# First and masked layers of a four-layer residual kernel: a unit's high-part products first, then its low-part products, each with its own wait

### Which function is being tuned?

```python
def reference(x, ids0, ids1, coeff, ids3, mask, w0, W1, b1, A1, B1, W2, b2, W3, b3, A3, B3):
    # layer 0: the "first" layer, a matrix per batch
    x = x + einsum('bsi,boi->bso', x, w0[ids0])
    # layer 1: shared matrix and low-rank pair
    x = x + einsum('bti,oi->bto', x, W1) + b1 + 2.0 * (x @ A1[ids1]) @ B1[ids1]
    # layer 2: the "masked" layer
    sign = (2 * mask - 1).astype(float32)
    x = x + einsum('bsi,oi->bso', x, W2) + b2 + einsum('bsi,bio->bso', x, sign) * coeff[:, None, None]
    # layer 3: shared matrix and low-rank pair
    x = x + einsum('bsd,od->bso', x, W3) + b3 + lora(x, A3[ids3], B3[ids3])
    return x
```

### What does the change do?

In the first layer a unit's eight products with the high part of the weights (512 columns each) are issued first, after a wait for `hi_ready`, and then its eight products with the low part (256 columns each), after a wait for `split_ready`. The first two units do this for each of their halves, with `part_hi` and `part_split` for the first half. In the masked layer a unit's sixteen products with the high part come first, after `hi_ready`, and then its eight with the low part, after `split_ready`. Waits for activations stand before the high products. The products, their operands, banks and number stay the same; only their order within a unit (a half unit for the first two) and the waits change.

```diff
@@ -1234,12 +1234,39 @@
                 nc.tensor.matmul(dst, lhs_hi, moving_lo, start=False, stop=False, skip_group_check=more)
                 return nc.tensor.matmul(dst, lhs_lo, moving_hi, start=False, stop=stop, skip_group_check=more)
 
-            def two(dst, u, col, moving, moving_hi, start, stop):
-
-                lhs_hi = hi_slot(u)[:, col * P:(col + 1) * P]
-                lhs_lo = lo_slot(u)[:, col * P:(col + 1) * P]
-                nc.tensor.matmul(dst, lhs_hi, moving, start=start, stop=False)
-                return nc.tensor.matmul(dst[:, 0:TOKENS], lhs_lo, moving_hi, start=False, stop=stop)
+            def high(g, i, ks):
+
+                t, b = own_at(g, 0, i)
+                j, o = 1 - t // OT, t % OT
+                u = unit(g, 0, i)
+                if u < IN_PARTS and ks[0] < HT:
+                    pe.wait_ge(part_hi, u + 1)
+                else:
+                    pe.wait_ge(hi_ready, split_units(g, 0, i))
+                for k in ks:
+                    if g == o == 0 and j == 1:
+                        pe.wait_ge(first_split, KT * b + k + 1)
+                    elif o == 0 and b == 0:
+                        pe.wait_ge(x_split, TILES * g + tile_at(j, k) + 1 - OT)
+                    nc.tensor.matmul(banks[2 * (t % 4) + b][:, :], hi_slot(u)[:, k * P:(k + 1) * P],
+                                     both_parts(SLOTS[g, 0][k // HT + 1, j + 1], k % HT, b),
+                                     start=k == 0, stop=False)
+
+            def low(g, i, ks):
+
+                t, b = own_at(g, 0, i)
+                j = 1 - t // OT
+                u = unit(g, 0, i)
+                if u < IN_PARTS and ks[0] < HT:
+                    pe.wait_ge(part_split, u + 1)
+                else:
+                    pe.wait_ge(split_ready, split_units(g, 0, i))
+                for k in ks:
+                    last = nc.tensor.matmul(banks[2 * (t % 4) + b][:, 0:TOKENS], lo_slot(u)[:, k * P:(k + 1) * P],
+                                            part(SLOTS[g, 0][k // HT + 1, j + 1], k % HT, 0)[:, b, :],
+                                            start=False, stop=k == KT - 1)
+                if ks[-1] == KT - 1:
+                    last.then_inc(units_done, 1)
 
             def unit_ready(g, layer, i):
                 u = unit(g, layer, i)
@@ -1248,6 +1275,8 @@
                     pe.wait_ge(hi_loaded[u % HI], 16 * hi_loads(u))
                 else:
                     pe.wait_ge(split_ready, split_units(g, layer, i))
+
+            halves = (list(range(HT)), list(range(HT, KT)))
 
             def own_layer(g, layer):
                 for i in range(OWN):
@@ -1264,30 +1293,33 @@
                         for m in (0, 1):
                             pe.wait_ge(sum_done, sum_at(g - 1, 3, (1, 2) if t < 2 else (2, 1), 2 * (t % 2) + m))
                     u = unit(g, layer, i)
-                    if u >= IN_PARTS:
-                        unit_ready(g, layer, i)
+                    if layer == 0:
+                        for ks in halves if u < IN_PARTS else (halves[0] + halves[1],):
+                            high(g, i, ks)
+                            low(g, i, ks)
+                        continue
+
+                    pe.wait_ge(hi_ready, split_units(g, layer, i))
                     ks = list(range(KT))
-                    if layer == 2 and o == 0:
+                    if o == 0:
                         ks = [HT + m for m in M_ORDER] + M_ORDER if j == 1 else M_ORDER + [HT + m for m in M_ORDER]
                     for n, k in enumerate(ks):
-                        if u < IN_PARTS and n % HT == 0:
-                            pe.wait_ge(split_ready if n else part_split, u + 1)
-                        if g == layer == o == 0 and j == 1:
-                            pe.wait_ge(first_split, KT * b + k + 1)
-                        elif o == 0 and b == 0:
-                            if layer == 0:
-                                pe.wait_ge(x_split, TILES * g + tile_at(j, k) + 1 - OT)
-                            else:
-                                c = (k // HT + 1, j + 1)
-                                pe.wait_ge(c_split, 4 * HT * g + HT * FINISHED.index(c) + M_AT[k % HT] + 1)
+                        if o == 0 and b == 0:
+                            c = (k // HT + 1, j + 1)
+                            pe.wait_ge(c_split, 4 * HT * g + HT * FINISHED.index(c) + M_AT[k % HT] + 1)
                         s = SLOTS[g, layer][k // HT + 1, j + 1]
-                        if layer == 0:
-                            last = two(banks[2 * (t % 4) + b], u, k, both_parts(s, k % HT, b),
-                                       part(s, k % HT, 0)[:, b, :], n == 0, n == KT - 1)
-                        else:
-                            last = three(own_bank(t)[:, b * TOKENS:(b + 1) * TOKENS], u, (k - o) % KT,
-                                         part(s, k % HT, 0)[:, b, :], part(s, k % HT, 1)[:, b, :],
-                                         n == 0, n == KT - 1)
+                        for h in range(2):
+                            col = (k - o) % KT
+                            nc.tensor.matmul(own_bank(t)[:, b * TOKENS:(b + 1) * TOKENS],
+                                             hi_slot(u)[:, col * P:(col + 1) * P], part(s, k % HT, h)[:, b, :],
+                                             start=n == h == 0, stop=False)
+                    pe.wait_ge(split_ready, split_units(g, layer, i))
+                    for n, k in enumerate(ks):
+                        s = SLOTS[g, layer][k // HT + 1, j + 1]
+                        col = (k - o) % KT
+                        last = nc.tensor.matmul(own_bank(t)[:, b * TOKENS:(b + 1) * TOKENS],
+                                                lo_slot(u)[:, col * P:(col + 1) * P], part(s, k % HT, 0)[:, b, :],
+                                                start=False, stop=n == KT - 1)
                     last.then_inc(units_done, 1)
 
             def product(g, layer, name, m, dst, operand, start, stop):
```

### What did one profiled run look like?

How to read it: one execution, slowest core, us unless ns; L and a number is a source line. 1 busy time by engine, 2 the same in 40 slices (tenths; PEclk the granted TensorE clock), 3 DMA queues, 4 the chain that set the end, 5 groups by cost and what they waited for, 6 DMA issues and landing times.

```text
span 731.3 us, 11138 instructions
## 1 busy us (share of the span) xinstructions
PE 722.1 (99%) x4299; PEld 640.4 (88%) x4299; DVE 537.0 (73%) x613; ACT 404.1 (55%) x512; POOL 112.3 (15%) x213
## 2 busy tenths in 40 slices
PE   7899999999999999999999999999999999999998
PEld 6788888888999999888888888888889999988886
DVE  4999789958899997993867887581289799658022
ACT  4666446445689896545344553433359799553210
POOL 4003011131111201140340050000001121001010
PEclk9999999999999999999999999999999999999999
DMA  8897989498589879689997689935537988764532
GB/s 302 278 353 215 380 329 406 161 372 301 178 299 354 286 250 362 244 300 405 410 395 251 222 283 391 378 115 200 198 120 259 322 317 277 264 217 173 190 137 106
DMA packets 62103, 201.11 MB, mean 275 GB/s; under 512 B 8210, under 2 KB 15122, under 8 KB 62050
## 3 DMA queue, kind: packets, MB, share of 16 engines
q1 hardware_dynamic: 42882, 131.35, 50.6%
q0 software_dynamic: 18592, 68.51, 26.0%
q10 hardware_dynamic: 576, 0.52, 0.2%
HBM read 153.70 MB, written 46.66 MB: 274 GB/s over the span
## 4 chain that ended last, share of the span: by engine, by line
PE 97%; DMA 2%; SPq 0%; DVE 0%; ACT 0%; issue 0%; POOL 0%
PE bank_pair L1234 22%; PE bank_pair L1233 22%; PE bank_pair L1235 22%; PE bank_pair L1241 16%; PE bank_pair L1242 8%; PE bank_pair L1312 4%; PE bank_pair L1319 2%; DMA val<-x_dram 1%; DMA w_lo_f<-w_dram 1%; DVE w_lo L882 0%; ACT w_hi L607 0%; SPq L437 0%; ACT act L607 0%; POOL val L557 0%; SPq L346 0%
## 5 line engine op out<-in xcount | busy, mean ns | idle before, releaser
L1233 PE MATMUL bank_pair<-act,w_hi 128*128 128x256 f32 (+1 forms) x960 | 319.7, 333 | 0.0
L1234 PE MATMUL bank_pair<-act,w_hi 128*128 128x256 f32 (+1 forms) x960 | 319.7, 333 | 0.0
L1235 PE MATMUL bank_pair<-act,w_lo 128*128 128x256 f32 (+1 forms) x960 | 319.2, 333 | 0.0
L882 DVE TENSOR_TENSOR w_lo<-w_lo_f,w_hi 128x1024 fp32r<-128x1024 f32 x146 | 177.9, 1220 | 43.8 <-ACT w_hi L607 43.4
L607 ACT ACTIVATE w_hi<-w_lo_f 128x1024 fp32r<-128x1024 f32 (+1 forms) x150 | 155.5, 1041 | 90.6 <-DMA w_lo_f<-w_dram 35.6
L1235 PEld LDWEIGHTS bank_pair<-act,w_lo 128*128 128x128 f32 x960 | 182.4, 190 | 17.8
L1233 PEld LDWEIGHTS bank_pair<-act,w_hi 128*128 128x128 f32 x960 | 182.4, 190 | 16.6
L1234 PEld LDWEIGHTS bank_pair<-act,w_hi 128*128 128x128 f32 x960 | 182.5, 190 | 16.0
L1241 PE MATMUL bank_pair<-act,w_hi 128*128 128x512 f32 x512 | 182.8, 402 | 3.9 <-DVE w_lo L966 2.0
L1242 PE MATMUL bank_pair<-act,w_lo 128*128 128x256 f32 x512 | 144.4, 282 | 0.0
L1241 PEld LDWEIGHTS bank_pair<-act,w_hi 128*128 128x128 f32 x512 | 96.9, 189 | 29.0 <-DVE w_lo L966 2.5
(11 more groups left out here) (50 smaller groups left out, 398.8 us busy)
## 6 DMA issues: line engine op xcount, KB each, us to landing
w_lo_f<-w_dram SPq DMA_DIRECT2D x90, 512.0 KB, 6.2
w_lo_f<-mask_dram SPq DMA_DIRECT2D x64, 512.0 KB, 4.7
kept_hi<-w_hi POOLq DMA_DIRECT2D x28, 512.0 KB, 6.4
kept_lo<-w_lo POOLq DMA_DIRECT2D x28, 512.0 KB, 7.7
aux<-w_dram POOLq DMA_DIRECT2D x32, 448.0 KB, 5.4
w_lo<-kept_lo SPq DMA_DIRECT2D x28, 512.0 KB, 3.8
w_hi<-kept_hi SPq DMA_DIRECT2D x28, 512.0 KB, 4.7
kept_b<-lora_b POOLq DMA_DIRECT2D x32, 256.0 KB, 9.6
```

Source lines behind the costliest of these rows:

```text
L882: tt(lo_slot(u), src, hi_slot(u).bitcast(F32), ALU.subtract).then_inc(split_ready, 1)
L1233: nc.tensor.matmul(dst, lhs_hi, moving_hi, start=start, stop=False, skip_group_check=more)
L1234: nc.tensor.matmul(dst, lhs_hi, moving_lo, start=False, stop=False, skip_group_check=more)
L1235: return nc.tensor.matmul(dst, lhs_lo, moving_hi, start=False, stop=stop, skip_group_check=more)
```

### What were the times without the change?

| | |
|---|---|
| median of three runs | 735.04 us |
| profiled execution | 733.04 us, its span 731.3 us |
| mean granted TensorE clock | 0.998 |
| TensorE busy | 722.1 us (99%) |
| VectorE busy | 537.0 us (73%) |
| ScalarE busy | 404.1 us (55%) |
| chain that ended last | TensorE 97%, DMA 2% |
| products of the first layers (lines 1241, 1242) | 512 of 512 columns, 512 of 256 columns |
| products of the masked layers (lines 1233 to 1235) | 3 x 512 of 256 columns |

### What was predicted before the run?

The prediction took TensorE to bound the kernel from about 20 us on. Its terms, -0.4 for the start, -0.6 for the rate and +0.3 for waits, summed to -0.7 us, so 734.3 us, range 730.8 to 737.6.

### Did it help?

The edit hardly moved the run time (-0.27%).

The kernel after the change takes 733.11 us, the median of 22 runs (730.75 to 736.61), beside 735.31 us for 22 runs of the kernel before (732.88 to 739.01). The ratio is 0.9973 with a 95% interval of 0.9961 to 0.9986: a small gain of about 2.0 us, well inside half a per cent. The profiled execution takes 732.59 us, its span is 730.8 us.

The account below looks back on a forecast made before the run.

Parts of the forecast that it names:

- The earlier start on high parts: At the fourth unit, high products start at 19.4 instead of 20.7 us but stop for activations: about 0.4 us won.
- The rate of products in runs: First layer: a pair falls from 0.352 to 0.340 us when split in runs; 0.6 us credited.
- the whole 6 us: First layer: saving over 512 pairs at 0.340 instead of 0.352 us, before any discount.
- the tenth: Share of the 6 us credited, 0.6 us, because the shared layer's stretch has half the DMA load.
- The added waits: A further, nearly always satisfied wait in each of 128 units: a few ns each, 0.3 us lost in all.
- The rival: Each added wait drains the pipeline some 40 ns in 128 units: 740 us; chance of slower 0.12.
- The masked layers: Their 256-column products stay at 0.120 us in another order; nothing expected.
- No change of over half a per cent: Whole kernel: 734.3 us, counted as the same, chance 0.68; faster 0.20, slower 0.12.

### Why the forecast held, and which of its steps missed

**Main cause.** The kernel became 0.27% faster (ratio 0.9973, 0.9961 to 0.9986). What the traces show of this is that in the first layers TensorE gets through the same products faster when it does eight of 512 columns in a row and then eight of 256, instead of one of each in turn. In the second group of batches a steady unit takes 2.793 us instead of 2.827, and the first layer 89.39 us instead of 90.45, 1.06 us less. With the order alone changed, behind the old single wait, it took the same 89.39 us; in all four traces that keep the old order and all of its products there, it took 90.45. In runs of four a unit took 2.807 us.

That accounts for about half of the 2.0 us. In the first group the same 33 ns over 28 steady units would be 0.9 us more (an estimate), but there it isn't shown as a gain of the kernel. In the two profiled executions the first group's first layer ended 0.3 us later after the change than before, and with the order alone it ended later still. The times can't part the causes: with the order alone the kernel took 734.40 us (ratio 0.9993, 0.9971 to 1.0015), which allows the whole gain and none. 60 units at 33 ns would come to 2.0 us, the size of the measured gain, but no run shows that all of it comes from there.

Nor is the old order always the slower one. In an execution of the kernel with only the masked layers changed, the first group's first layer ran in turns at 2.773 us a unit, 347 ns a pair, and the second group's at 2.827. So the new order replaces a rhythm that varies, mostly 353 ns a pair, by a steady 349. What sets the rhythm in turns stays open. The starts in the traces show where the nanoseconds go (mean distance to the next start):

| products | ns to the next start |
|---|---|
| in turns: 512 columns, then 256, in most traces | 236 and 117 |
| in turns, first group with only the masked layers changed | 230 and 117 |
| run of eight of 512, by position | 233, 236, 228, 232, 231, 227, 227, 227 |
| run of eight of 256, by position | 113, 119, then 120 six times |
| masked layers, 256 only, any order | 120 |
| low-rank products, 256 columns, weights of 32 columns | 114 |

A product of 512 columns needs 227 ns in a long run and, in the slower rhythm, 236 ns on average in turns. In a run it comes down to 227 only after about five of its kind. The neighbouring product of 256 columns is at 117 ns in turns and near 119 ns in a run. In sum 353 ns fall to 349 for a pair. That is as far as the runs show it. It isn't simply the passage from short to long products that costs this, as the 230 ns in turns has that passage in every pair. The low-rank products' row is the chain's `113.98 7.27 PE bank_pair L1312 x64`, whose weights have 32 columns instead of 128; so the spacing differed with the weights loaded. The Trainium skill, "TensorE: Matmul & The Clock Gate", section "Back-to-back issue gap", says that the spacing of matmuls in a real kernel is set by both the weight load and the matmul; the 120 beside 114 ns here agrees. By its formula for an isolated matmul, N / 2.4 + 2.5 ns, the spacing would be 109 and 216 ns, an estimate; the trace has 120 and 227, and the measurement decides.

**The earlier start on high parts: 0.4 us forecast, hidden by the clock in the trace.** The forecast followed the fourth unit: high products from the end of its high part on, a stop at the fifth of them for activations, and so only 0.4 us at the fifth unit. The steps of this are in the trace after, the high products at 19.83 instead of 20.72 us and the stop until 21.43. But the fifth unit began 1.3 us later, at 24.95 us instead of 23.63, because the half-clock stretch of 3.41 us now fell from 21.5 us on, where it costs 1.7 us, and before from 9.1 us on. Less those 1.7 us the fifth unit would begin at about 23.25 us (an estimate), 0.4 us sooner, as forecast. The clock of this stretch stood nowhere in the sum. With the change in the first four units alone the kernel took 734.28 us (ratio 0.9987, 0.9969 to 1.0005), and its fifth unit began at 24.34 us. So whether the start wins or loses anything on average isn't settled. It has no part in the 1.06 us of the second group, as the trace with the order alone has them whole.

**The rate of products in runs: 0.6 us forecast, 1.06 us measured in one of the two groups.** This is the term that was mis-sized: it was set at 0.6 us for both groups together. The forecast found 6 us from the means of the other layers' stretches, and then credited a tenth of it, with less DMA load in the shared layer as the reason. Both halves were wrong. The 0.220 us read for a product of 512 columns came from 91 products in 20 us, among which some of 256 columns (six, after the change) stand; the starts show 0.227. And the load of the DMA was no cause: the shared layers start such products 227 ns apart throughout, with the DMA at 0.5 and at 0.9 of its time (128 to 148 us and 300 to 360 us before the change). With 0.227 and 0.120 the same sum gives 353 - 347 = 6 ns a pair, 3 us over 512 pairs. From that the slow first products of each run are to be taken, which leaves about 2 us if all 64 units were in the slower rhythm before. That the sum came near the result is luck: with the whole 6 us in it, it would have been 728.9 us, outside the range, and the tenth rested on the DMA load, which had no part.

**The added waits: 0.3 us forecast as a loss, none measured.** The rival, a wait that drains the pipeline for 40 ns, is shown wrong: the masked layers got two waits a unit in place of one, and took 92.16 us with and without them, in both groups and with the masked layers' change alone (735.02 us, ratio 0.9999). In the first layer a unit took 2.793 us with the single old wait and with the two new ones, and the product behind a new unit's wait starts 120 ns after the low one before it, like any other.

**The masked layers: nothing forecast, nothing measured.** Every product there has 256 columns, and 120 ns lie between two starts in either order.

**Where part of the gain can go again.** In group 2 all of it came through, 1.06 us. In group 1 VectorE and the DMA follow close behind. The first unit of the second half needs its last activation split by VectorE, which ran without a pause from 50 to 61 us. Before, that split ended at 59.6 us and TensorE asked for it at 60.1. In the new order the high products ask for it 0.8 us sooner in a unit. With the order alone, the split ended at 60.7 us and TensorE stood still for 1.3 us; after the full change TensorE was late enough by its start not to wait. Further on, low-rank products wait behind a VectorE pass held by a weight's landing: 0.5 us after the change, 1.2 with the order alone, but also 0.8 with only the masked layers changed, where TensorE reached the shared layer 1.1 us later than before the change. So this wait goes by when the weight lands, and not only by how early TensorE is. With two low products left out of 28 units in group 1, 6.6 us for TensorE, the kernel gained 3.6 us (ratio 0.9951, 0.9929 to 0.9973); with 7.5 us taken in group 2 it gained 3.0 us (0.9959, 0.9929 to 0.9990), part of the rest lost to the lower clock. So a gain of TensorE in group 1 can be lost in part even when it is small, depending on the execution, and one of several microseconds is lost in part in either group.

**No change of over half a per cent, 734.3 us, range 730.8 to 737.6.** All three held. The forecast gain of 0.7 us was short of the 2.0 measured; the term for the rate is short of what one group alone showed, and where the rest comes from isn't shown.

### What carries over to other kernels?

Where TensorE is busy throughout and products of two lengths alternate, try those of one length in long runs. Size the gain from distances between starts at full clock, in more than one execution (here 349 ns a pair in runs against 353 in most stretches in turns, but 347 in one), and not from the mean of a stretch that mixes shapes. A wait that is already satisfied costs nothing that the trace shows. Before counting a gain of the busiest engine in full, look how close the next engine's hand-overs are: here one of them had 0.5 us to spare.

### What did the runs show of the hardware?

In the traces TensorE fell to 1.2 GHz for 3.41 us once or twice, in one for 6.83 us at a stretch (from 19.8 us on, with only the masked layers changed), each time near an idle spell of about 2 us or more, but not behind each one: before the change it fell at 9.1 us, after an idle spell that ended at 8.55 us, and not after the one that ended at 20.72 us. Where such a stretch falls decides what it costs. Of 35 runs of the kernel before, 18 with a mean granted clock of 0.998 (one stretch, as in the traces with that clock) took 734.4 us on average and 13 with 0.995 (twice that length) took 736.1, a difference of 1.6 us, half a stretch. Of the 22 runs after the change, the 16 at 0.997 or 0.998 averaged 733.1 us and the 4 at 0.995 averaged 735.2. At like clocks the change is thus worth 1.3 and 0.9 us, somewhat less than the 2.0 of all runs and near the 1.06 us that the second group shows. The 35 runs were not taken together with the 22, so this comparison is rough. Whether fewer runs with 0.995 after the change are chance stays open.
